# The masked experts' stage, regrouped over eight batches and five engines, with products of no use on TensorE at the start of the second attention

## Chip, core and metric

The kernel runs on one core of a Trainium2 chip. Its engines are TensorE (PE in the rows; PEld is its loading of weights), VectorE (DVE), ScalarE (ACT), GpSimd (POOL) and SyncE (SP), which starts the transfers. The metric is the device time of one execution in microseconds; the number that is predicted and compared is the median of several executions.

## What is computed

Two transformer layers with modulation, on 8 batches of 256 tokens of 128 channels. Layer 0 has a differential attention and a routed layer of 16 experts whose routing works across batches; layer 1 has an attention with a decay and a dense layer of eight experts and a shared one. The change touches the routed layer of layer 0 and the start of layer 1's attention.

```python
def _L0_ffn_ref(x, wg, bg, w1, b1, w2, b2, gamma, beta):
    ...
    route = masked / denom * capacity
    route_e = jnp.transpose(route, (2, 0, 1))
    max_len = S // 2
    _, seq_ids = jax.lax.top_k(route_e, max_len)
    ...
    h = jax.nn.gelu(h, approximate=False)
    out = jnp.einsum('eblf,efd->ebld', h, w2) + b2[:, None, None, :]
    outs = jnp.zeros_like(x).at[b_idx, seq_ids].add(out)
    z = x + outs
    mu = z.mean(-1, keepdims=True)
    var = ((z - mu) ** 2).mean(-1, keepdims=True)
    return (z - mu) / jnp.sqrt(var + LN_EPS) * gamma + beta
...
h = _layernorm(x, axis=-1) * (1 + ca) + sa
x = x + ga * _L0_attn_ref(h, ...)
h = _layernorm(x, axis=-1) * (1 + cb) + sb
x = x + gb * _L0_ffn_ref(h, ...)
...
h = _layernorm(x, axis=-1) * (1 + ca) + sa
x = x + ga * _L1_attn_ref(h, ...)
```

## The kernel before, in words

Each engine has its own hand-written list of instructions, in order; semaphores tie the lists together. There is no scheduler: what stands ahead on an engine's list goes first, and a wait holds up all that is behind it. The whole of x stays on the chip in `x_all`, the input of layer 0's experts in `h2t` (channels by tokens).

**First attention and its end.** A batch takes 32 heads. In the first pass of ScalarE's list behind the last batch (`b == B`) the exponential of the routing's logits for the first six batches (`exp_logits`, tile `ex`) and a load of Gelu's table (`table_for`) stand between the last copy of attention sums (`ot`) and the copy of their transposition (`ok`), from which VectorE's last steps go on.

**Routing.** TensorE makes the hidden rows of all 16 experts, `hidden(n)` for 16 tiles n, nine of them ahead of the transposition of the routing table (`HIDDEN_AHEAD`). VectorE then takes the 128 best tokens of each expert and batch in 16 rounds and ends with the masks `selb` and `sel`. Meanwhile TensorE does 34 products of ones that nobody reads (`keep_warm`, `TOPK_WARM`).

**Experts.** For each batch: TensorE spreads the mask over the hidden rows (`mask`, into banks 0 to 3), VectorE multiplies it in (`mask_hidden`, tile `hm`), TensorE sums the second layer, the bias rows and, by a product with the identity, the residual (a copy `h2c` of `h2t` made by ScalarE) into one of two banks (`ps_pv`). VectorE takes mean and variance (`zmv`), GpSimd the inverse deviation (`zrs`, a sum and a power), VectorE normalises (`zn`), GpSimd multiplies by gamma (`zg`), adds beta (`zb`) and adds into x. `experts0` is one batch of this on each engine; `over_pairs` runs the first four as a loop and the last four written out, with the first head's preparation for layer 1's batch 0 (its layer norm `xn`, transposition, `ht`, `qk`, the split `hl`, `v`) put between them in four pieces. When `hl` is ready SyncE spreads the stacked queries and keys by DMA.

**Second attention.** 16 heads for each batch; `body1` is one batch. A head is two products of scores (TensorE), a clip (VectorE), the decay (GpSimd, tile `dec`), a maximum (VectorE, `negmax`), the exponential (ScalarE, `prob`), four transpositions (TensorE), a copy (ScalarE, `probt`), and every four heads the product with v (`pv1`). The split of the last layer's weights into high and low parts stands here too: `w1_high` on ScalarE ahead of the first exponential, `w1_low` on VectorE behind the last clip of batch 0.

## Time and profile before

| | |
|---|---|
| median of 3 runs | 728.58 us (724.03 to 729.7) |
| profiled execution | 719.15 us, of it the span of instructions 717.4 us |
| mean granted TensorE clock | 0.946 of full speed |
| busy: TensorE, VectorE, ScalarE, GpSimd | 626.1, 502.4, 464.5, 340.1 us |
| first attention | up to about 255 us |
| routing | about 255 to 285.7 us |
| experts | 285.7 to 332.8 us |
| second attention | 332.8 to about 565 us |
| last layer | about 565 us to the end |

Times inside the execution count from the span's first instruction. A busy share is a mean over stages that have different limits, so the stages are read one by one. The profiled execution is 9.4 us shorter than the median of the timed ones; sums are made against its own time.

### The profile page before, as it was taken

To read this page: it belongs to the slowest core of one execution; us is meant where nothing else is said; L and a number is where in the kernel's file an instruction comes from. 1 tells how busy PE (TensorE), PEld (TensorE's weight loads), DVE (VectorE), ACT (ScalarE), POOL (GpSimd) and SP (SyncE) were. 2 spreads that over 40 slices of the span, in tenths; PEclk is the share of its full clock that TensorE was granted. 3 is DMA by queue.
4 is the path that set the end of the run, shared out by engine and by line. 5 is a ranking of instruction groups with operands and counts; after the bars stand their busy time and mean duration, and the time that the engine had idled before them with its cause. 6 is when DMAs were issued, how large, how long until landed. Compare 5 with 4: busy or idle time off the path is not lost.

```text
span 717.4 us, 14931 instructions
## 1 busy us (share of the span) xinstructions
PE 626.1 (87%) x5061; PEld 403.0 (56%) x5062; DVE 502.4 (70%) x1211; ACT 464.5 (65%) x982; POOL 340.1 (47%) x567
## 2 busy tenths in 40 slices
PE   4789899898899988866989889889898799999996
PEld 2444444444444533755656556556565566988885
DVE  3668988988989468564778988988987221754456
ACT  2158888888888775013878889889899667033320
POOL 4253656766764510465657877877787100000000
PEclk9859999999999999995879999999999889999999
DMA  8313413422422000002102012012010000000000
GB/s 328 93 26 96 104 45 91 116 48 76 117 52 71 26 1 0 1 0 59 44 16 61 23 37 60 16 46 60 16 45 2 0 1 1 8 9 16 8 8 15
DMA packets 20301, 33.08 MB, mean 46 GB/s; under 512 B 4778, under 2 KB 12371, under 8 KB 20100
## 3 DMA queue, kind: packets, MB, share of 16 engines
q1 hardware_dynamic: 20196, 32.12, 16.5%
q8 instruction: 41, 0.67, 0.4%
q14 instruction: 32, 0.26, 0.1%
q0 software_dynamic: 32, 0.02, 0.0%
HBM read 8.95 MB, written 1.07 MB: 14 GB/s over the span
## 4 chain that ended last, share of the span: by engine, by line
PE 53%; DVE 19%; ACT 14%; issue 9%; POOL 4%; DMA 0%; DVEq 0%; POOLq 0%; ACTq 0%; SPq 0%
PE bank L1715 9%; PE bank L1660 7%; DVE negmax L984 7%; PE bank L1391 6%; PE bank L1370 5%; PE bank L1587 4%; ACT prob L830 4%; PE bank L1417 3%; PE bank L1598 3%; PE bank L1577 3%; DVE negmax L1203 2%; ACT hid L887 2%; PE bank L1406 2%; ACT probt L839 2%; DVE clip L1196 2%
## 5 line engine op out<-in xcount | busy, mean ns | idle before, releaser
L984 DVE TENSOR_REDUCE negmax<-bank 128x2 f32<-128x512 f32 x256 | 164.4, 686 | 29.0 <-PE bank L1370 27.7
L655 POOL TENSOR_TENSOR dec<-clip,w_late 128x512 f32<-128x512 f32 x128 | 139.2, 1094 | 49.8 <-DVE clip L1196 41.2
L697 ACT ACTIVATE probs<-bank 128x512 f32<-128x512 f32 x256 | 138.8, 595 | 34.9 <-PE bank L1377 33.8
L830 ACT ACTIVATE prob<-dec,negmax 128x256 f32<-128x256 f32 x256 | 116.6, 511 | 16.4 <-DVE negmax L1203 15.4
L1196 DVE TENSOR_SCALAR clip<-bank 128x512 f32<-128x512 f32 x128 | 87.1, 680 | 32.0 <-PE bank L1577 30.0
L1587 PE MATMUL bank<-w_early,prob 128*128 128x128 f32 x512 | 86.8, 294 | 14.8 <-ACT prob L830 14.5
L887 ACT ACTIVATE hid<-bank,w_late 128x512 f32<-128x512 f32 x72 | 49.4, 687 | 66.8 <-PE bank L1660 65.7
L1391 PE MATMUL bank<-probs,v 128*32 128x256 f32 x1024 | 83.4, 398 | 6.7 <-ACT ot L703 6.4
L1203 DVE TENSOR_REDUCE negmax<-dec 128x2 f32<-128x512 f32 x128 | 86.3, 675 | 0.0
L1370 PEld LDWEIGHTS bank<-stack 32*128 32x128 f32 x512 | 41.5, 194 | 72.9 <-DVE negmax L984 57.7
L839 ACT ACTIVATE probt<-bank 128x512 f32<-128x512 f32 x128 | 75.8, 593 | 10.1 <-PE bank L1587 10.0
L1370 PE MATMUL bank<-stack 32*128 32x256 f32 x512 | 68.1, 342 | 16.0 <-DVE negmax L984 14.8
L1587 PEld LDWEIGHTS bank<-w_early,prob 128*128 128x128 f32 x512 | 55.5, 144 | 35.6 <-ACT prob L830 23.1
L1577 PE MATMUL bank<-stack 32*128 32x256 f32 x256 | 66.1, 341 | 5.6 <-DVE clip L1196 2.9
L1715 PE MATMUL bank<-w_late,hid 128*128 128x128 f32 x576 | 67.6, 275 | 0.8 <-ACT hid L887 0.8
L1715 PEld LDWEIGHTS bank<-w_late,hid 128*128 128x128 f32 x576 | 66.1, 191 | 2.6 <-ACT hid L887 1.2
L1377 PE MATMUL bank<-stack 32*128 32x256 f32 x512 | 66.3, 336 | 0.1
L1660 PE MATMUL bank<-stack,w1s 128*128 128x512 f32 x216 | 64.3, 437 | 1.7 <-ACT hid L887 0.3
L1577 PEld LDWEIGHTS bank<-stack 32*128 32x128 f32 x256 | 39.2, 192 | 33.8 <-issue 20.0
L1660 PEld LDWEIGHTS bank<-stack,w1s 128*128 128x128 f32 x216 | 38.8, 201 | 24.0 <-ACT hid L887 17.5
L1310 DVE SCALAR_TENSOR_TENSOR acc<-bank,w,acc 128x128 f32<-128x128 f32 x112 | 39.3, 351 | 4.0
L1377 PEld LDWEIGHTS bank<-stack 32*128 32x128 f32 x512 | 39.5, 188 | 3.9 <-ACT probs L697 3.1
(225 smaller groups left out, 904.1 us busy)
## 6 DMA issues: line engine op xcount, KB each, us to landing
stack<-hl SPq DMA_DIRECT2D x96, 128.0 KB
stack<-hl SPq DMA_DIRECT2D x128, 64.0 KB, 2.1
w_late<-in_late SPq DMA_DIRECT2D x1, 3379.0 KB, 15.0
tabs<-table_rows SPq DMA_DIRECT2D x8, 256.0 KB, 3.2
tabs<-table_rows SPq DMA_DIRECT2D x8, 128.0 KB, 3.4
out<-x_all SPq DMA_DIRECT2D x8, 128.0 KB, 1.9
w_early<-in_early SPq DMA_DIRECT2D x1, 960.0 KB, 5.9
x_all<-in_x SPq DMA_DIRECT2D x1, 896.0 KB, 7.2
```

The source lines that it names most:

```text
L655: gp.tensor_tensor(dec[:, u % 4, :], clip[:, u % 2, :], wl("decay"), ALU.mult).then_inc(c_mul, 1)
L697: nc.scalar.activation(probs[:, r % 2, j, :], ps_t[n % 3][:, :], ACT.Exp, scale=SCALE0).then_inc(s_exp, 1)
L830: ins = nc.scalar.activation(prob1[:, h % 2, t * T:(t + 1) * T], dec[:, h % 4, t * T:(t + 1) * T], ACT.Exp, bias=negmax1[:, h % 4, t:t + 1])
L984: nc.vector.tensor_reduce(negmax[:, g, w, :, j], ps_s[n % 3][:, :].rearrange("p (t k) -> p t k", t=NT), AX.X, ALU.max, negate=True).then_i ...
L1196: nc.vector.tensor_scalar(clip[:, u % 2, :], ps_a[u % 2][:, :], -CLAMP / SCALE1, CLAMP / SCALE1, ALU.max, ALU.min).then_inc(c_clip, 1)
L1370: ins = mm(ps_s[(n + i) % 3][:, half_a], stack[rows, ka % SLOTS, 0, w, tok], stack[rows, ka % SLOTS, 1, w, :], start=True, stop=True)
L1377: ins = mm(ps_t[(mm_ + i) % 3][:, half_a], stack[rows, kb % SLOTS, 1, w, tok], stack[rows, kb % SLOTS, 0, w, :], start=True, stop=True)
L1391: ins = mm(ps_o[32 * j:32 * j + 32, w * T:(w + 1) * T], v32[:, t, J * g + j, :], probs[:, r % 2, j, t * T:(t + 1) * T], start=(t == 0), st ...
L1577: ins = mm(ps_a[h % 2][:, t * T:(t + 1) * T], stack1[rows_j, g, 0, t * 128:(t + 1) * 128], stack1[rows_j, g, 1, :], start=True, stop=True)
L1587: ins = nc.tensor.transpose(ps_b[h % 2][:, k * T + t * 128:k * T + (t + 1) * 128], prob1[:, h % 2, t * T + k * 128:t * T + (k + 1) * 128], ...
L1660: ins = mm(ps_b[n % 2][:, :], w1s[:, wp, cols], h4s[:, q % 2, xp, :], start=(wp + xp == 0), stop=(wp == 1))
L1715: mm(o, hid[:, q % 2, f, tok], wl("w2b", f * C, C), start=(f % 2 == 0), stop=(f % 2 == 1 and f >= 2))
```

## The change

- The residual leaves the second half of each sum: `residual(b)` starts the sum straight from `h2t`. For batches 0 to 3 it runs ahead of the 30 products of no use (34 before) while VectorE still picks tokens; for 4 to 7 ahead of their own sums. Each batch has its own half bank (`ps_z`), some of them used twice, with waits on `s_zn`.
- The masks of two batches are made ahead, and TensorE makes the mask of batch b+2 behind the sum of batch b.
- Normalising moves from VectorE to ScalarE (`z_normalise`), with scale `zrs` and bias `znm`, minus mean times inverse deviation; GpSimd makes `znm` with two small products more for each batch. GpSimd does gamma and beta of batch b-1 behind the inverse deviation of batch b (`z_affine`). The sum into x moves from GpSimd to VectorE, two batches late (`z_into_x`).
- All eight batches are written out. The pieces of layer 1's preparation stand ahead of batches 3 to 7 instead of 4 to 7.
- The split of the last layer's weights: the high part goes to ScalarE behind the routing, with the load of Exp's table after it; the low part to GpSimd, in nine pieces of 256 columns, ahead of the experts.
- `exp_logits` goes from step 10 to step 8 of that pass of ScalarE, Gelu's table to step 12, behind the copy `ok`. `HIDDEN_AHEAD` is 8.
- On TensorE six products of no use stand between the last sum and the first scores, and two in each of the first ten heads of batch 0 (`idle_work`, into bank 5).

```diff
-HIDDEN_AHEAD = 9
+HIDDEN_AHEAD = 8
...
-TOPK_WARM = 34
+TOPK_WARM = 30
+RESIDUAL_AHEAD = 4
...
+        ps_z = [banks[i][:, 0:T] for i in (4, 5, 7, 6, 4, 5, 7, 4)]
...
-        def over_pairs(eng, body, ahead):
-
-
-            with eng.Fori(0, B // 2 - 2) as pair:
-                for i in range(2):
-                    body(2 * pair + i, i)
-            for b in range(B - 4, B):
-                ahead(-1, [range(0, 2), range(2, 4), range(4, 6), range(6, H)][b - (B - 4)])
-                body(b, b % 2, last=(b == B - 1))
+        ahead = {3: range(0, 2), 4: range(2, 4), 5: range(4, 6), 6: range(6, 9), 7: range(9, H)}
...
-            def experts0(b, i, last=False):
+            def z_inverse(b):
+                i = b % 2
                 gp.wait_ge(s_zmv, b + 1)
                 gp.tensor_tensor(zrs[:, i, :], zmv[:, i, :, 1], eps_c[:, :], ALU.add).then_inc(s_zeps, 1)
+                gp.tensor_tensor(znm[:, i, :], zmv[:, i, :, 0], minus[:, :], ALU.mult)
                 gp.wait_ge(s_zeps, b + 1)
                 gp.tensor_tensor(zrs[:, i, :], zrs[:, i, :], half[:, :], ALU.pow).then_inc(s_zrs, 1)
-                gp.wait_ge(s_zn, b + 3)
+                gp.wait_ge(s_zrs, b + 1)
+                gp.tensor_tensor(znm[:, i, :], znm[:, i, :], zrs[:, i, :], ALU.mult).then_inc(s_znm, 1)
+
+            def z_affine(b):
+                i = b % 2
+                gp.wait_ge(s_zn, b + 1)
                 gp.tensor_tensor(zg[:, i, :, :], zn[:, i, :, :], tabs[:, ds(b), 2, :].broadcast_to([128, NT, C]),
                                  ALU.mult).then_inc(s_zg, 1)
                 gp.wait_ge(s_zg, b + 1)
+                ge(gp, s_zx, b - 1)
                 gp.tensor_tensor(zb[:, i, :, :], zg[:, i, :, :], tabs[:, ds(b), 3, :].broadcast_to([128, NT, C]),
                                  ALU.add).then_inc(s_zb, 1)
-                gp.wait_ge(s_zb, b + 1)
-                gp.tensor_tensor(x_all[:, ds(NT * b, NT), :], x_all[:, ds(NT * b, NT), :], zb[:, i, :, :],
-                                 ALU.add).then_inc(s_zx, 1)
...
+            def w1_low():
+
+                gp.wait_ge(f_w1h, 1)
+                for f in range(0, NF1, 2):
+                    cols = slice(f * 128, f * 128 + 256)
+                    ins = gp.tensor_tensor(w1s[:, 1, cols], wl("w1b")[:, cols], w1s[:, 0, cols].bitcast(F32), ALU.subtract)
+                ins.then_inc(f_w1l, 1)
+
+            gp.memset(minus[:, :], -1.0).then_inc(s_setg, 1)
+            w1_low()
+            gp.wait_ge(s_setg, 5)
+            for b in range(B):
+                body1(-1, ahead.get(b, ()))
+                z_inverse(b)
+                if b >= 1:
+                    z_affine(b - 1)
+            z_affine(B - 1)
...
-                    if b == B and p == 10:
+                    if b == B and p == 8:
                         exp_logits(0, EARLY_TILES, 1)
+                    if b == B and p == 12:
                         table_for(ACT.Gelu)
...
+            def w1_high():
+
+                act.wait_ge(s_rt, 1)
+                nc.scalar.activation(w1s[:, 0, :], wl("w1b"), ACT.Copy).then_inc(f_w1h, 1)
+
+            w1_high()
+            table_for(ACT.Exp)
...
+            def z_normalise(b):
+                i = b % 2
+                act.wait_ge(s_znm, b + 1)
+                ge(act, s_zg, b - 1)
+                for t in range(NT):
+                    ins = nc.scalar.activation(zn[:, i, t, :], ps_z[b][:, t * C:(t + 1) * C], ACT.Identity,
+                                               scale=zrs[:, i, t:t + 1], bias=znm[:, i, t:t + 1])
+                ins.then_inc(s_zn, 1)
+
+            for b in range(B):
+                body1(-1, ahead.get(b, ()))
+                z_normalise(b)
...
+            def z_moments(b):
+                i = b % 2
...
+                    ins = nc.vector.bn_stats(zst[:, i, t, :], ps_z[b][:, t * C:(t + 1) * C])
...
+                ge(dve, s_znm, b - 1)
...
-                dve.wait_ge(s_zrs, b + 1)
-                for t in range(NT):
-                    ins = nc.vector.tensor_scalar(zn[:, i, t, :], ps_pv[i][:, t * C:(t + 1) * C],
-                                                  zmv[:, i, t, 0:1], zrs[:, i, t:t + 1], ALU.subtract, ALU.mult)
-                ins.then_inc(s_zn, 1)
+
+            def z_into_x(b):
+                dve.wait_ge(s_zb, b + 1)
+                nc.vector.tensor_tensor(x_all[:, ds(NT * b, NT), :], x_all[:, ds(NT * b, NT), :], zb[:, b % 2, :, :],
+                                        ALU.add).then_inc(s_zx, 1)
...
+            mask_hidden(0)
+            mask_hidden(1)
...
-            over_pairs(dve, experts0, body1)
+            for b in range(B):
+                body1(-1, ahead.get(b, ()))
+                z_moments(b)
+                if b + 2 < B:
+                    mask_hidden(b + 2)
+                if b >= 2:
+                    z_into_x(b - 2)
+            z_into_x(B - 2)
+            z_into_x(B - 1)
...
+            def residual(b):
+
+
+                for t in range(NT):
+                    mm(ps_z[b][:, t * C:(t + 1) * C], h2t[:, T * b + t * 128:T * b + (t + 1) * 128], ident,
+                       start=(t == 0), stop=False)
+
             for n in range(HIDDEN_AHEAD, 16):
                 hidden(n)
+            pe.wait_ge(s_ot, 4 * B)
+            for b in range(RESIDUAL_AHEAD):
+                residual(b)
             for _ in range(TOPK_WARM):
-                keep_warm(ps_m[0], 512)
...
-            def experts0(b, i, last=False):
-                if not last:
-                    mask(b + 1, 1 - i)
+            def experts0(b):
+                i = b % 2
                 pe.wait_ge(s_hm, b + 1)
-                pe.wait_ge(s_h2c, b + 1)
-                pe.wait_ge(s_zn, b + 1)
+                if b >= RESIDUAL_AHEAD:
+                    pe.wait_ge(s_zn, [1, 2, 3, 5][b - RESIDUAL_AHEAD])
+                    residual(b)
                 for t in range(NT):
-                    o = ps_pv[i][:, t * C:(t + 1) * C]
+                    o = ps_z[b][:, t * C:(t + 1) * C]
+                    tok = slice(t * 128, (t + 1) * 128)
                     for f in range(NF0):
-                        mm(o, hm[:, i, f, t * 128:(t + 1) * 128], wl("w2", f * C, C), start=(f == 0), stop=False)
-                    mm(o, sel[:, t * 128:(t + 1) * 128], b2m[:, ds(b), :].rearrange("p a c -> p (a c)"),
-                       start=False, stop=False)
-                    ins = mm(o, h2c[:, i, t * 128:(t + 1) * 128], ident, start=False, stop=True)
+                        mm(o, hm[:, i, f, tok], wl("w2", f * C, C), start=False, stop=False)
+                    ins = mm(o, sel[:, tok], b2m[:, b, :], start=False, stop=(t == NT - 1))
                 ins.then_inc(s_z, 1)
-
+                if b + 2 < B:
+                    mask(b + 2)
...
+                if b == 0 and r == 0:
+                    pe.wait_ge(s_zn, B)
...
+                    if b == 0 and u < 10:
+                        idle_work(2)
...
-            mask(0, 0)
-            over_pairs(pe, experts0, body1)
-            pe.wait_ge(s_zn, B + 2)
-
+            def idle_work(n):
+
+                for _ in range(n):
+                    keep_warm(ps_pv[1], 512)
+
+            mask(0)
+            mask(1)
+            for b in range(B):
+                if b == 5:
+                    pe.wait_ge(s_zn, 4)
+                body1(-1, ahead.get(b, ()))
+                experts0(b)
+
+            pe.wait_ge(s_zn, 6)
+            idle_work(6)
             run_loop(pe, body1, past=2, started=True, last=before_last1)
```

On GpSimd, in the experts, rows of two neighbouring batches in a row: `zrs` is the inverse deviation, `znm` the new bias, `zg` and `zb` gamma and beta. Before:

```order
L622 TENSOR_TENSOR zrs<-zmv,eps_c 128x2
L624 TENSOR_TENSOR zrs<-zrs,half 128x2
L626 TENSOR_TENSOR zg<-zn,tabs 128x256
L629 TENSOR_TENSOR zb<-zg,tabs 128x256
L632 TENSOR_TENSOR x_all<-x_all,zb 128x256
L622 TENSOR_TENSOR zrs<-zmv,eps_c 128x2
```

Now:

```order
L618 TENSOR_TENSOR zrs<-zmv,eps_c 128x2
L619 TENSOR_TENSOR znm<-zmv,minus 128x2
L621 TENSOR_TENSOR zrs<-zrs,half 128x2
L623 TENSOR_TENSOR znm<-znm,zrs 128x2
L628 TENSOR_TENSOR zg<-zn,tabs 128x256
L632 TENSOR_TENSOR zb<-zg,tabs 128x256
L618 TENSOR_TENSOR zrs<-zmv,eps_c 128x2
```

Two small products come in, the sum into `x_all` goes, and gamma and beta are those of the batch before.

On TensorE, from the last batch's sums into the first heads (`hm` masked hidden rows, `stack` scores, `prob` transpositions, `idle_rows` products of no use). Before:

```order
L1563 MATMUL bank<-w_late,hm 128x128 x4
L1564 MATMUL bank<-b2m,sel 128x128
L1566 MATMUL bank<-w_early,h2c 128x128
L1563 MATMUL bank<-w_late,hm 128x128 x4
L1564 MATMUL bank<-b2m,sel 128x128
L1566 MATMUL bank<-w_early,h2c 128x128
L1577 MATMUL bank<-stack 128x256 x10
L1587 MATMUL bank<-w_early,prob 128x128 x4
L1412 MATMUL bank<-w_early,xn 128x128 x2
```

Now:

```order
L1675 MATMUL bank<-wrec,ht 128x128 x2
L1566 MATMUL bank<-w_early,h2t 128x128 x2
L1599 MATMUL bank<-w_late,hm 128x128 x4
L1600 MATMUL bank<-b2m,sel 128x128
L1599 MATMUL bank<-w_late,hm 128x128 x4
L1600 MATMUL bank<-b2m,sel 128x128
L1370 MATMUL bank<-idle_rows 128x512 x6
L1612 MATMUL bank<-stack 128x256 x2
L1370 MATMUL bank<-idle_rows 128x512 x2
L1612 MATMUL bank<-stack 128x256 x2
L1370 MATMUL bank<-idle_rows 128x512 x2
L1612 MATMUL bank<-stack 128x256 x2
L1370 MATMUL bank<-idle_rows 128x512 x2
```

The residual (`h2t`) stands ahead of the sum, and pairs of idle products stand behind each head's scores.

On VectorE, from the last batch's moments to the first clips (`zst` and `zmv` moments, `clip` the scores' clip). Before:

```order
L1221 TENSOR_TENSOR hl<-bank,hl 128x256 x2
L1154 BN_STATS zst<-bank 128x6 x2
L395 MEMSET spare 128x1
L1159 BN_AGGR zmv<-zst 128x2 x2
L1163 TENSOR_SCALAR zn<-bank,zmv,zrs 128x128 x2
L1196 TENSOR_SCALAR clip<-bank 128x512
L1174 BN_STATS stats_0<-x_all 128x6 x2
```

Now:

```order
L1186 TENSOR_TENSOR x_all<-x_all,zb 128x256
L1175 BN_STATS zst<-bank 128x6 x2
L390 MEMSET spare 128x1
L1181 BN_AGGR zmv<-zst 128x2 x2
L1186 TENSOR_TENSOR x_all<-x_all,zb 128x256 x3
L1217 TENSOR_SCALAR clip<-bank 128x512
L1195 BN_STATS stats_0<-x_all 128x6 x2
```

Normalising is gone, and three sums into `x_all` stand ahead of the first clip.

## Rows read from the trace of the kernel before

**Rows 1.** PE, PEld, DVE, ACT, POOL busy, granted clock (1.00: 2.4 GHz), experts.
```profile
300.00:310.00 10.00, 6.76 (x56) 6.13 (x56) 6.21 (x25) 1.00 (x3) 6.98 (x12) 1.00 0.00 0
```
**Rows 2.** The same view, two microseconds each, around the low clock.
```profile
320.00:322.00 2.00, 0.00 (x0) 0.00 (x0) 0.46 (x5) 0.54 (x2) 1.68 (x4) 1.00 0.02 4
322.00:324.00 2.00, 0.68 (x3) 0.69 (x4) 1.26 (x4) 0.00 (x0) 1.24 (x2) 0.65 0.00 0
346.00:348.00 2.00, 2.00 (x12) 1.41 (x12) 1.39 (x3) 0.80 (x3) 0.61 (x1) 0.88 0.00 0
```
**Rows 3.** Timeline, end of the first attention: start, duration, engine, line, instruction.
```profile
252.96 0.63 PE L1406 MATMUL bank<-w_early,ot 128*128 128x128 f32 x4 [0.81 <-ACT ot L703]
253.08 1.28 ACT L770 ACT_TABLE_LOAD   x1
...
254.48 0.26 ACT L710 ACTIVATE ok<-bank 128x144 f32<-128x144 f32 x1
```
**Rows 4.** Timeline, the routing's transposition.
```profile
268.03 0.49 DVE L1126 SCALAR_TENSOR_TENSOR rt<-pick,den 128x128 f32<-128x128 f32 x2
...
268.87 0.38 PE L1535 MATMUL bank<-w_early,rt 128*128 128x128 f32 x2
```
**Rows 5.** Timeline of VectorE, end of the routing; GpSimd and VectorE in the experts.
```profile
285.43 0.29 DVE L1139 TENSOR_SCALAR sel<-route 128x256 f32<-128x256 f32 x1
...
293.43 0.19 POOL L622 TENSOR_TENSOR zrs<-zmv,eps_c 128x2 f32<-128x2 f32 x1 [31.23 <-DVE zmv L1159]
...
302.31 0.19 POOL L622 TENSOR_TENSOR zrs<-zmv,eps_c 128x2 f32<-128x2 f32 x1
302.59 0.70 POOL L624 TENSOR_TENSOR zrs<-zrs,half 128x2 f32<-128x2 f32 x1
...
306.75 0.19 POOL L622 TENSOR_TENSOR zrs<-zmv,eps_c 128x2 f32<-128x2 f32 x1
```
**Rows 6.** Groups of GpSimd's instructions in the experts: busy us, mean ns | idle before.
```profile
L626 POOL TENSOR_TENSOR zg<-zn,tabs 128x256 f32<-128x256 f32 x8 | 5.8, 730 | 7.2 <-DVE zn L1163 7.2
...
L624 POOL TENSOR_TENSOR zrs<-zrs,half 128x2 f32<-128x2 f32 x8 | 5.6, 698 | 0.6
...
L622 POOL TENSOR_TENSOR zrs<-zmv,eps_c 128x2 f32<-128x2 f32 x8 | 1.6, 194 | 37.2 <-DVE zmv L1159 37.2
```
**Rows 7.** Timeline of VectorE, heads 0, 5, 6, 7 and 8 of the second attention.
```profile
332.83 0.69 DVE L1196 TENSOR_SCALAR clip<-bank 128x512 f32<-128x512 f32 x1 [0.59 <-PE bank L1577]
...
341.37 0.69 DVE L1196 TENSOR_SCALAR clip<-bank 128x512 f32<-128x512 f32 x1 [0.19 <-PE bank L1577]
...
343.14 0.69 DVE L1196 TENSOR_SCALAR clip<-bank 128x512 f32<-128x512 f32 x1 [0.48 <-PE bank L1577]
...
346.62 0.69 DVE L1196 TENSOR_SCALAR clip<-bank 128x512 f32<-128x512 f32 x1 [2.19 <-PE bank L1577]
...
347.82 0.68 DVE L1196 TENSOR_SCALAR clip<-bank 128x512 f32<-128x512 f32 x1
```
**Rows 8.** Timeline, split of the last layer's weights, next to GpSimd.
```profile
357.76 2.28 POOL L655 TENSOR_TENSOR dec<-clip,w_late 128x512 f32<-128x512 f32 x2 [0.92 <-DVE clip L1196]
...
359.38 3.07 DVE L1251 TENSOR_TENSOR w1s<-w_late,w1s 128x2304 fp32r<-128x2304 f32 x1
...
362.38 0.68 DVE L1196 TENSOR_SCALAR clip<-bank 128x512 f32<-128x512 f32 x1
```
**Rows 9.** Timeline of VectorE, clips of batch 1, first clips of batches 2 and 3.
```profile
373.79 0.69 DVE L1196 TENSOR_SCALAR clip<-bank 128x512 f32<-128x512 f32 x1 [2.35 <-PE bank L1577]
...
377.26 0.69 DVE L1196 TENSOR_SCALAR clip<-bank 128x512 f32<-128x512 f32 x1 [2.19 <-PE bank L1577]
...
391.37 0.69 DVE L1196 TENSOR_SCALAR clip<-bank 128x512 f32<-128x512 f32 x1 [0.76 <-PE bank L1577]
...
418.65 0.69 DVE L1196 TENSOR_SCALAR clip<-bank 128x512 f32<-128x512 f32 x1 [0.76 <-PE bank L1577]
```
**Rows 10.** Timeline, products of no use ahead of the experts.
```profile
275.87 7.29 PE L1346 MATMUL bank<-idle_rows 128*128 128x512 bf16 x33
```

41 lines of the change are left out of this document (11 added, 30 removed).

## The prediction

> **What bounds the kernel now.** I read the windows of busy time first, to find stages in which no engine is full, then the timeline of the stage that the change rebuilds, then the head of the second attention, where the granted clock falls.
>
> In the middle of the experts TensorE is busy 6.76 us of 10, VectorE 6.21, GpSimd 6.98, ScalarE 1.00, at the full clock of 2.4 GHz [rows 1]. Nobody is full: the stage is a circle of waits. One batch takes 306.75 - 302.31 = 4.44 us on GpSimd [rows 5], and the groups show why: before each `zg` GpSimd waits for VectorE's normalising, 7.2 us in eight batches, while VectorE in turn had waited for GpSimd's power [rows 6]. From the end of the mask `sel` (285.72) to the first clip of the second attention (332.83) it takes 47.1 us [rows 5, 7].
>
> Then the clock. After a stretch in which TensorE has nothing to do (0.00 of 2.00 us) the granted clock goes to 0.65 on the way to 0.50, that is to 1.2 GHz, and full speed is back only near 347 us [rows 2]. At the low clock a head takes 343.14 - 341.37 = 1.77 us and the head with the projections 3.48; at the full clock the next takes 1.20. The rows name TensorE as what VectorE waited for [rows 7]. Batch 0 takes 362.38 - 332.83 = 29.55 us, batch 1 28.99, batch 2, which has more work (batch 0's finish), only 27.28 [rows 7 to 9]. In batch 0 there is also the split of the weights, 3.07 us on VectorE with the next clip behind it [rows 8]; in batch 1 two waits for TensorE of 2.35 and 2.19 us [rows 9].
>
> **The change part by part.**
>
> *Ahead of the experts.* ScalarE's copy `ok` starts at 254.48, though TensorE's transposition was over at 252.96 + 0.63 = 253.59; a table load stood between [rows 3]. The load goes behind the copy, worth up to 0.9 us. What is late next is TensorE's row of hidden products, which the same load delays through Gelu; I take 0.6, bounds 0 and 0.9. The routing table was ready at 268.52 and was transposed at 268.87 [rows 4]; one hidden product fewer ahead of it gives back up to 0.35, I take 0.3. Together 0.9.
>
> *The weights' split.* The high part and Exp's table move to ScalarE's time behind the hidden rows, the low part to GpSimd, which before was idle for 31.23 us up to its first variance [rows 5]. Nine pieces of 256 columns at about 0.73 (as `zg`, same width [rows 6]) are 6.6 us; started near 282.5 they end near 289.5, before the first variance is due. If the cover is gone, the excess falls on the first batches one for one. VectorE's last mask steps (0.29 us each [rows 5]) now run beside GpSimd: 0 to 0.7 us each in turn waiting for one of those pieces; I charge 0.3.
>
> *The experts.* GpSimd is the fullest engine and its list sets the beat. Per batch: variance 0.19, power 0.70 and two small products like the first, 2 x 0.19, then `zg` and `zb` at 0.73 [rows 6]: 2.73, and six hand-overs within the engine of up to 302.59 - 302.31 - 0.19 = 0.09 [rows 5], of which I take 0.07: 3.15 us in place of 4.44. The normalising that it waited for is now asked for a batch later, so that wait goes. TensorE loses the residual's two products of six for the first four batches and stays under its present 3.0 us per batch (6.76 in 10 us, at 4.44 per batch); VectorE swaps 0.73 of normalising for a sum into x and has no round trip left.
>
> The first full batch of that list is batch 1. In the old kernel the first variance came at 293.43 with TensorE at the low clock for part of it [rows 5]; now two batches should be through at 293.7, because the residual stands ready and the pause before the masks is shorter (extra fill of 16 passes against 4 products at 7.29/33 = 0.22 us [rows 10]). Then seven batches at 3.15 give 315.8; the inverse deviation of layer 1's first norm, 0.2 + 0.7 with hand-overs, 1.0; gamma and beta of the last batch 1.6; and one gap that I cannot hide: ahead of batch 6 VectorE's split of `hl` waits for a chain through TensorE, ScalarE and VectorE, for which I charge 2.3. That is 320.7, and with the last sum into x the first clip stands at 321.2.
>
> One resource is new: VectorE's sums into x run while GpSimd works without pause. The nearest row is the split of the weights: GpSimd's decay ran to 357.76 + 2.28 = 360.04, VectorE's instruction began at 359.38 and took 3.07, so it ended at 362.45, as if it had got going only when GpSimd was done [rows 8]. A sum of 256 columns takes perhaps 0.4 (a clip of 512 takes 0.69 [rows 7]). If each of the seven sums in this stretch holds GpSimd up for so long, the first clip comes at 324.0; if none does, at 321.2. I take the middle, 322.4. With 0.9 from ahead and 0.3 lost at the mask that is 321.8, a gain of 11.0 on 332.83.
>
> The page "SBUF — State Buffer" of the Trainium skill, section "SBUF: two separate sides", has a rule that speaks against this move: a VectorE instruction with two SBUF inputs and a GpSimd instruction that reads SBUF exclude each other for the whole of an instruction. The trace agrees where it can be seen, with the 0.66 us by which the split had to wait [rows 8]. By that rule the clip would come at 324.0, and the kernel 1.6 us later than I forecast.
>
> *The first heads.* Taking the 3.07 us of the split away leaves batch 0 at 26.5. The waits for TensorE in [rows 7], 0.19 + 0.48 + 2.19, bound what the low clock costs at 2.9; I take 2.0 and have 24.5 for a batch 0 at the full clock. The idle products cost 20 x 0.22 = 4.4 us of TensorE, 8.8 at the low clock. In the first four heads TensorE has only scores and waits anyway, so they cost nothing; in heads 4 to 9 there are 12, 2.6 us, of which I charge half, since a head at 1.20 us leaves TensorE a little room [rows 7]. The six ahead of the first scores lie in the wait for the first clip. But there is too little to fill that wait: behind TensorE's last sum come moments, inverse deviation, normalising, gamma and beta and the sum into x, about 0.8 + 1.4 + 0.8 + 1.6 + 0.4 = 5.0 us, while the six products last 1.3 us and two heads of scores with their pairs under 2; then both score banks are full until the first clip is over, some 3 us later. [rows 2] show the clock falling after such a pause, so I expect it to fall here and, with idle pairs filling every head, to come back some heads sooner than before. For that stretch I charge 2.5, bounds 0 and 5 (three heads at 1.77 + 0.88 in place of 1.20, and a step of projections). Batch 0: 24.5 + 1.3 + 2.5 = 28.3, a gain of 1.3, bounds -1.5 and +3.8.
>
> *Batch 1.* The split is no longer ahead of it, and with that pause the later fall of the clock goes. It is worth at least 28.99 - 27.28 = 1.7 and at most the two waits of 4.5 [rows 9]; I take 3.0, as batch 2 carries more work.
>
> *Sum.* 11.0 + 1.3 + 3.0 = 15.3 us. On the profiled execution, 719.15, that gives 703.9; on the median, 728.58, it gives 713. I assume that the 9.4 us between the two stay as they are.
>
> **The rivals.**
>
> *The clock holds.* If six products and the pairs bridge the pause, batch 0 takes 25.8 and the gain there is 3.8: 710.8. With the experts at their short bound as well, 709.6. For it speaks that TensorE is denser through the whole stage; against it the 3 us before the first clip.
>
> *Collisions and a long fall.* VectorE's sums and GpSimd's list hold each other up to the full bound (324.0, 1.6 lost), the first idle pairs run at the low clock (batch 0 at 31.0, 2.7 lost) and batch 1 gives only 1.7: the gain is 9.4 - 1.5 + 1.7, so 719.
>
> *Nothing gained in the experts.* If TensorE ran the stage at 1.2 GHz, its 3.0 us of products per batch would be near 6, longer than the old beat of 4.44, and the regrouping would not show. What stays is 3.07 and batch 1: about 723. Against it: the clock was 1.00 in the old stage with a sparser TensorE [rows 1].
>
> *Slower.* The idle pairs stand on TensorE's list ahead of the work. If the clock falls in the pause and stays low through batches 0 and 1, each of the first ten heads takes 1.77 + 0.88 = 2.65 instead of the old mean of 29.55/16 = 1.85, 8 us more; the 16 heads of batch 1 go at 1.77 to 3.48 [rows 7] instead of a mean of 28.99/16 = 1.81, at 2.4 some 9 us more. Against the 11.0 won up to the first clip and the 3.07 of the split that is 732, slower than before by 0.4%, and by over 1% when the fall lasts into batch 2. It decides where the low clock lasts longer than about 45 us. For it: full speed took from 323 to 347 us to come back [rows 2]. Against: idle products only add to what TensorE does then.
>
> **How the numbers follow.** Forecast 0.55; the clock holds 0.2; collisions and a long fall 0.13; nothing gained 0.07; slower 0.05. The predicted time is the forecast's, 713. The range takes in the clock that holds with every bound on its good side (0.9 + 11.6 + 3.8 + 4.5 = 20.8, 708, and some 3 us by which medians of three differ: 705) and collisions (719, and 3 more: 722). Under 1%, 7.3 us, a measurement of this kernel can hardly tell a change from none; faster by more than that means under 721.3, which forecast, clock and most of the collisions give: 0.84. Slower by over 1% only in the worst part of the last case, 0.04; the rest, 0.12, is no change.
>
> **What would show it.** In the changed trace GpSimd's `zrs` rows should stand 3.1 to 3.6 us apart in batches 1 to 5, the first clip near 322, ScalarE's table load gone from the second attention's first exponential, and no instruction of 3 us on VectorE at the end of batch 0. The granted clock should dip just before or in the first heads and be full again by head 8. Batch 0 should take 26 to 30 us by its clips, batch 1 about 26. I am wrong if the beat of the experts stays over 4 us (then another engine than GpSimd holds it), or if the low clock lasts beyond head 10.

## The result and the profile after

The changed kernel took 704.28 us (median of 4 runs, 700.53 to 709.12), the kernel before, beside it, 726.31 (4 runs, 723.81 to 729.70): a ratio of 0.9698, 95% interval 0.962 to 0.9775. That is faster, and 0.7 us below the lower end of the range, 705; the forecast was 713. The comparisons leave disturbed runs out. A second measurement (below) gave 703.62 against 721.97, ratio 0.9765, 0.971 to 0.982.

The two profiled executions differ by 719.15 - 703.72 = 15.4 us; the sum in the prediction was 15.3. So the total of the profiled execution came out as summed and the median did not, and both have to be explained.

The windows of the changed kernel (PE, PEld, DVE, ACT, POOL busy, granted clock, DMA), which answer to [rows 1, 2]:

```profile
284.00:290.00 6.00, 3.17 (x18) 2.64 (x18) 4.15 (x7) 0.00 (x0) 4.38 (x7) 0.73 0.01 3
290.00:296.00 6.00, 6.00 (x40) 5.72 (x40) 2.14 (x8) 0.81 (x2) 1.19 (x4) 0.70 0.00 0
300.00:310.00 10.00, 8.95 (x77) 8.31 (x76) 7.55 (x31) 2.88 (x7) 8.96 (x20) 1.00 0.01 2
320.00:322.00 2.00, 0.14 (x1) 0.00 (x0) 0.93 (x1) 0.01 (x1) 1.92 (x3) 1.00 0.40 98
...
324.00:326.00 2.00, 1.78 (x6) 0.62 (x4) 1.98 (x4) 0.15 (x1) 1.92 (x4) 0.57 0.28 66
326.00:330.00 4.00, 4.00 (x13) 2.46 (x12) 3.92 (x6) 1.99 (x5) 3.14 (x4) 0.50 0.00 0
...
348.00:350.00 2.00, 2.00 (x9) 1.45 (x10) 1.96 (x8) 2.00 (x6) 1.72 (x3) 0.54 0.41 101
350.00:354.00 4.00, 4.00 (x25) 2.18 (x24) 1.68 (x4) 1.80 (x5) 1.76 (x4) 0.50 0.03 8
```

In the middle of the experts GpSimd and TensorE are now busy 8.96 and 8.95 us of 10, where [rows 1] had 6.98 and 6.76: the circle of waits is gone there and both engines are nearly full. At the start of the stage the clock is low for a while (0.73, then 0.70). TensorE still pauses before the first heads (0.14 of 2.00 us), and the clock falls behind the pause. It falls once more at 348 us, in batch 1, where no stall stands any more.

The timeline of ScalarE at the end of the first attention, against [rows 3]: the table load now stands behind the copy `ok`. The first row is the last copy of attention sums.

```profile
252.33 0.60 ACT L719 ACTIVATE ot<-bank 128x512 f32<-128x512 f32 x1 [0.76 <-PE bank L1415]
...
253.73 0.29 ACT L726 ACTIVATE ok<-bank 128x144 f32<-128x144 f32 x1 [0.81 <-PE bank L1430]
254.04 1.28 ACT L787 ACT_TABLE_LOAD   x1
```

The timeline of VectorE at the end of the routing, against [rows 4, 5]:

```profile
267.28 0.49 DVE L1147 SCALAR_TENSOR_TENSOR rt<-pick,den 128x128 f32<-128x128 f32 x2
...
284.19 0.82 DVE L1159 TENSOR_SCALAR selb<-route 128x256 bf16<-128x256 f32 x1
285.05 0.69 DVE L1160 TENSOR_SCALAR sel<-route 128x256 f32<-128x256 f32 x1
```

The last `ot` and `selb` of the kernel before, from its timelines:

```profile
252.22 0.60 ACT L703 ACTIVATE ot<-bank 128x512 f32<-128x512 f32 x1 [1.01 <-PE bank L1391]
...
285.10 0.29 DVE L1138 TENSOR_SCALAR selb<-route 128x256 bf16<-128x256 f32 x1
```

The timeline of GpSimd, from the split of the weights to the last batch's gamma, against [rows 5]:

```profile
282.08 6.29 POOL L687 TENSOR_TENSOR w1s<-w_late,w1s 128x256 fp32r<-128x256 f32 x9 [20.85 <-ACT w1s L832]
...
293.67 0.19 POOL L618 TENSOR_TENSOR zrs<-zmv,eps_c 128x2 f32<-128x2 f32 x1 [5.30 <-DVE zmv L1181]
...
296.74 0.19 POOL L618 TENSOR_TENSOR zrs<-zmv,eps_c 128x2 f32<-128x2 f32 x1 [1.81 <-DVE zmv L1181]
299.44 0.19 POOL L618 TENSOR_TENSOR zrs<-zmv,eps_c 128x2 f32<-128x2 f32 x1
303.28 0.19 POOL L618 TENSOR_TENSOR zrs<-zmv,eps_c 128x2 f32<-128x2 f32 x1
306.34 0.19 POOL L618 TENSOR_TENSOR zrs<-zmv,eps_c 128x2 f32<-128x2 f32 x1
...
317.81 0.28 POOL L618 TENSOR_TENSOR zrs<-zmv,eps_c 128x2 f32<-128x2 f32 x1 [0.72 <-DVE zmv L1181]
...
320.61 0.72 POOL L628 TENSOR_TENSOR zg<-zn,tabs 128x256 f32<-128x256 f32 x1
```

The routing table was ready 0.75 us sooner than in [rows 4], and `selb` began 0.91 us sooner (284.19 against 285.10). Counted from the last `ot`, within each execution, it is 31.86 against 32.88 us, 1.02 us less. Then `selb` took 0.82 and `sel` 0.69 us beside GpSimd's nine pieces, so that `sel` ended at 285.74; before it was 285.72 [rows 5]. A beat of GpSimd's list is 306.34 - 303.28 = 3.06 us in place of 4.44; the seven beats are 3.07, 2.70, 3.84 (with the inverse deviation of layer 1's first norm in it), 3.06, 3.46, 4.43 and 3.58 us. From the first `zrs` to the last it takes 24.14 us; before, 330.50 - 293.43 = 37.07.

The first clip of batches 0, 1 and 2 and two waits in batches 0 and 1, against [rows 7 to 9]:

```profile
322.57 0.68 DVE L1217 TENSOR_SCALAR clip<-bank 128x512 f32<-128x512 f32 x1
...
334.38 0.69 DVE L1217 TENSOR_SCALAR clip<-bank 128x512 f32<-128x512 f32 x1 [1.03 <-PE bank L1612]
...
347.79 0.68 DVE L1217 TENSOR_SCALAR clip<-bank 128x512 f32<-128x512 f32 x1
...
353.22 0.69 DVE L1217 TENSOR_SCALAR clip<-bank 128x512 f32<-128x512 f32 x1 [2.32 <-PE bank L1612]
...
375.94 0.69 DVE L1217 TENSOR_SCALAR clip<-bank 128x512 f32<-128x512 f32 x1 [0.77 <-PE bank L1612]
```

The first clip came 332.83 - 322.57 = 10.26 us earlier. Batch 0 took 347.79 - 322.57 = 25.22 us (29.55 before), batch 1 28.15 (28.99 before). Later batches take 27.28 to 27.30 in both.

### The profile page after: what moved, and what is told of

It reads as the page before. It is cut to its first block, busy times and chain, and to the rows that moved or that the text cites. A ratio compares the mean times of both kernels' runs of the same rounds, so it can differ in the third digit from the quotient of the medians.

```text
span 701.9 us, 14923 instructions
## 1 busy us (share of the span) xinstructions
PE 623.7 (89%) x5081; PEld 400.2 (57%) x5084; DVE 498.0 (71%) x1201; ACT 467.2 (67%) x991; POOL 343.9 (49%) x585
## 3 DMA queue, kind: packets, MB, share of 16 engines
HBM read 8.95 MB, written 1.07 MB: 14 GB/s over the span
## 4 chain that ended last, share of the span: by engine, by line
PE 54%; DVE 18%; ACT 15%; issue 8%; POOL 3%; DMA 0%; ACTq 0%; DVEq 0%; SPq 0%; POOLq 0%
PE bank L1765 9%; PE bank L1699 7%; DVE negmax L1005 7%; PE bank L1415 6%; PE bank L1394 6%; PE bank L1622 5%; ACT prob L846 4%; PE bank L1441 3%; PE bank L1612 3%; PE bank L1635 3%; ACT probt L855 2%; PE bank L1430 2%; ACT hid L903 2%; DVE clip L1217 2%; DVE negmax L1224 2%
## 5 line engine op out<-in xcount | busy, mean ns | idle before, releaser
L655 POOL TENSOR_TENSOR dec<-clip,w_late 128x512 f32<-128x512 f32 x128 | 139.2, 1093 | 46.8 <-DVE clip L1217 37.7
L1217 DVE TENSOR_SCALAR clip<-bank 128x512 f32<-128x512 f32 x128 | 87.2, 681 | 29.2 <-PE bank L1612 28.1
L1622 PEld LDWEIGHTS bank<-w_early,prob 128*128 128x128 f32 x512 | 55.0, 143 | 31.2 <-ACT prob L846 18.3
```

Of the source, the lines that this page charges most:

```text
L655: gp.tensor_tensor(dec[:, u % 4, :], clip[:, u % 2, :], wl("decay"), ALU.mult).then_inc(c_mul, 1)
L1217: nc.vector.tensor_scalar(clip[:, u % 2, :], ps_a[u % 2][:, :], -CLAMP / SCALE1, CLAMP / SCALE1, ALU.max, ALU.min).then_inc(c_clip, 1)
L1622: ins = nc.tensor.transpose(ps_b[h % 2][:, k * T + t * 128:k * T + (t + 1) * 128], prob1[:, h % 2, t * T + k * 128:t * T + (k + 1) * 128], ...
```

## The experiments

One table serves them all. It is read from the timeline of VectorE in each profile: the end of `sel`, the time from there to the first clip of the second attention ("experts"), and batches 0 to 2 from first clip to first clip. The first column of numbers is the time of that same execution. Every later batch takes 27.3 us in every row, but for two of 28.2 (after_split_back2 and after_low_later) and one of 29.8 (after_low_later2), each in batch 3. No run takes the regrouping of the experts apart (residual ahead of the sums, normalising on ScalarE, the sum into x on VectorE), so what each part of it carries is not shown. The other two parts, each alone in the kernel before, leave the stage at 44.4 us (split) and 49.6 us (idle products), where the change as a whole brings it to 36.8.

| kernel, execution | us | `sel` ends | experts | batch 0 | batch 1 | batch 2 |
|---|---|---|---|---|---|---|
| before, first profile | 719.15 | 285.7 | 47.1 | 29.6 | 29.0 | 27.3 |
| before_again1 | 720.14 | 287.6 | 46.8 | 29.2 | 27.5 | 28.0 |
| before_again2 | 724.71 | 291.3 | 47.5 | 29.5 | 27.5 | 28.1 |
| before_again3 | 719.98 | 287.2 | 46.9 | 29.3 | 27.5 | 28.0 |
| before_again4 | 717.34 | 284.0 | 47.1 | 29.6 | 27.4 | 28.1 |
| before_again5 | 728.73 | 296.0 | 46.9 | 29.4 | 27.5 | 28.0 |
| before_idle | 732.72 | 296.4 | 49.6 | 29.0 | 28.6 | 28.1 |
| before_split | 716.11 | 289.7 | 44.4 | 27.4 | 26.0 | 27.3 |
| changed, first profile | 703.72 | 285.7 | 36.8 | 25.2 | 28.2 | 27.3 |
| after_again | 701.69 | 283.5 | 36.9 | 25.3 | 28.2 | 27.3 |
| after_look | 700.09 | 282.0 | 36.8 | 25.2 | 28.2 | 27.3 |
| after_no_idle | 704.52 | 287.8 | 34.2 | 25.6 | 27.6 | 28.1 |
| after_filled_pause | 705.40 | 288.6 | 34.2 | 27.4 | 26.0 | 28.2 |
| after_split_back | 716.12 | 291.2 | 34.5 | 31.2 | 28.9 | 27.3 |
| after_split_back2 | 714.33 | 289.2 | 34.5 | 31.1 | 28.8 | 28.3 |
| after_low_later | 716.67 | 294.3 | 34.2 | 25.3 | 32.6 | 28.3 |
| after_low_later2 | 704.06 | 283.3 | 34.6 | 27.7 | 26.0 | 29.5 |

### Where the base's extra microseconds lie

My theory for the miss was that the profiled execution of the kernel before was one of its short ones, and the three timed ones were long. Five more profiles of the unchanged kernel were to tell it from a fixed gap between profiled and timed executions.

> The kernel before, unchanged, profiled once more. Theory A (the 7 us that the medians show beyond the profiles were in the base: the profiled execution of before was one of its short ones, and what varies is how long TensorE stays at 1.2 GHz): another profiled execution has a span of 720 to 728, and what it has more than the first lies in stretches of low clock, not in the experts' circle of waits. Theory B (a fixed gap between profiled and timed executions): the span is again 717.4 within 1.

> The same once more, for the spread. Theory A: a span that differs from the first two by 2 us or more, with the difference in the stretches of low clock. Theory B: 717.4 within 1.

> The kernel before, unchanged, a third look. Theory A: the granted clock between 239 and 260 us decides the group: where it is 1.00 up to 250 us, the last mask step ends at 285.5 to 288 us and the execution takes 717 to 721; where it is 0.50 there, the mask ends 4 to 11 us later and the execution takes 723 to 733. Rival B: a long execution with 1.00 there, or a short one with 0.50.

> The kernel before, unchanged, a fourth look. Theory A as in the third: 1.00 up to 250 us goes with 717 to 721, 0.50 with 723 to 733. Rival B: the two do not go together.

> The kernel before, unchanged, a fifth look. Theory A as in the third: 1.00 up to 250 us goes with 717 to 721, 0.50 with 723 to 733. Rival B: the two do not go together.

In 47 more executions of the kernel before, these five among them, 27 took 716.8 to 722.0 us and 20 took 722.8 to 728.8; the median is 721.2. The times alone leave hardly a gap between the two groups. Which it is, the profile shows ahead of everything that the change touches. The windows of the first profile:

```profile
239.00:250.00 11.00, 10.31 (x110) 6.24 (x111) 4.12 (x43) 8.75 (x19) 5.77 (x10) 1.00 0.01 3
250.00:260.00 10.00, 7.96 (x46) 3.34 (x46) 5.72 (x19) 6.80 (x14) 1.07 (x2) 1.00 0.01 2
```

And of before_again5, whose execution took 728.73 us:

```profile
239.00:250.00 11.00, 11.00 (x75) 7.17 (x78) 0.73 (x5) 5.33 (x11) 6.89 (x12) 0.55 0.05 15
250.00:260.00 10.00, 9.91 (x68) 4.87 (x64) 3.39 (x38) 5.15 (x10) 0.00 (x0) 0.50 0.00 0
```

At the end of the first attention the granted clock is 1.00 in one and 0.55, then 0.50, in the other, and VectorE, which waits for TensorE there (8.2 us at one instruction, 3.0 in the first profile), falls from 4.12 + 5.72 us of work in these 21 us to 0.73 + 3.39. `sel` ends 10.3 us later (296.0 against 285.7), and the execution is 728.73 - 719.15 = 9.6 us longer. The other profiles fit: at 1.00 up to 250 us 720.14, 719.98 and 717.34, at 0.53 (before_again2) 724.71. The span of the first of the five, 718.4 us, missed theory A's 720 to 728 and lay within theory B's 1 us; the second, 722.9, and the fifth, 726.9, rule theory B out. Theory A stands. What makes the clock fall there is open: TensorE was as busy ahead of it in both (4.36 of 5 us and 3.69 of 4 from 230 to 239 us in before_again5, 4.52 and 3.89 in the first profile).

### The changed kernel again

> The changed kernel itself once more, beside more runs of the kernel before on the same chip. Theory A (the change is worth what the two profiled executions differ by, 15.5 us; the rest of the 22 us between the first medians was the scatter of the kernel before, whose low-clock stretches come and go): ratio 0.975 to 0.982, a gain of 13 to 18 us, and a median of 703 to 708 where the kernel before has 721. Theory B (the changed kernel is really 22 us faster, because its low-clock stretches are shorter on average): ratio 0.968 to 0.971.

> The changed kernel, unchanged, one more look. Theory A: as in the kernel before, full clock up to 250 us goes with 700 to 705, 0.50 there with 706 to 717. Rival B (the changed kernel's gain is partly that this stretch is rarer): full clock, which alone decides nothing. First clip 34 to 37 us behind the end of sel, batches 0 to 2 together 80.5 to 82.

703.62 us (6 runs, 701.69 to 709.08) against 721.97: ratio 0.9765, interval 0.971 to 0.982, so theory A, some 17 us. The other profiled execution took 700.09. In all three profiles of the changed kernel the clock is full from 239 to 260 us. Of its eleven executions three took over 706 (706.78, 709.08, 709.12). Whether the early low clock is rarer in it than the 20 of 47 in the kernel before, eleven executions can't tell; that stays open. All three profiles show the same stages to 0.1 us, the fall in batch 1 with them.

### The idle products

```diff
 def idle_work(n):
-    for _ in range(n):
+    for _ in range(0):
         keep_warm(ps_pv[1], 512)
```

> The changed kernel without the 26 products of no use at the start of the second attention. Theory (they only shorten a fall of the clock that comes anyway): the first clip stays at 322.6 within 1, batch 0 goes from 25.2 to 26.5 to 28, so 1 to 3 us longer than the changed kernel, 0.974 of before. Rival (they are most of the gain, since without them the low clock lasts into batch 1): 5 to 10 us longer, 0.98 or more of before.

The changed kernel without them: 707.71 us (4 runs), ratio 0.9817, interval 0.9712 to 0.9921, which overlaps with the changed kernel's. In the trace the first fall lasts twice as long. Its windows:

```profile
318.00:321.00 3.00, 0.00 (x0) 0.00 (x0) 0.84 (x1) 0.81 (x2) 2.76 (x6) 1.00 0.40 94
321.00:335.00 14.00, 10.39 (x33) 7.17 (x34) 10.64 (x22) 6.17 (x14) 9.48 (x12) 0.52 0.11 28
```

0.52 for 14 us, where the changed kernel is low for some 7. Yet batch 0 is 25.6 us against 25.2, and batches 0 to 2 together 81.3 against 80.7. So by the stages the idle products are worth about 0.6 us: less than the 1 to 3 us expected, with batch 0 below the 26.5 to 28 expected, and far from the rival's 5 to 10. The interval of the ratio takes in the theory's 0.974 and the rival's 0.98 and tells nothing. That the products shorten the fall is not shown: after_low_later2 (below), which has them, is low as long, in this window of its profile,

```profile
318.00:331.00 13.00, 12.39 (x37) 7.22 (x38) 9.73 (x19) 6.33 (x14) 8.81 (x11) 0.50 0.09 21
```

and so are both profiles with the split put back (0.50 from 327 to 340 and from 325 to 338 us).

The same 26 products in the kernel before:

```diff
+                    if b == 0 and u < 10:
+                        idle_work(2)
...
+            idle_work(6)
             run_loop(pe, body1, past=2, started=True, last=before_last1)
```

> The kernel before with only the 26 products of no use put in at the same places. Theory: batch 0 of the second attention gains 1 to 2 us from an earlier return of the clock, batch 1 is as before since the split of the weights still stalls it: 0.995 to 1.0. Rival (the products are most of the gain): 0.985 or less. Third (they stand in the way): 1.003 or more.

725.52 us (10 runs), ratio 1.0052, interval 1.0012 to 1.0092: that is the third theory, they stand in the way. The profiled execution has the low clock near 245 us as well, so its stages and not its total are to be read. Batch 0 is 29.0 us against 29.2 to 29.6, but the stage of the experts takes 49.6 us against 46.8 to 47.5. One row of TensorE and one of VectorE show where:

```profile
342.82 2.43 PE L1346 MATMUL bank<-idle_rows 128*128 128x512 bf16 x6 [2.69 <-DVE zn L1163]
...
346.01 0.69 DVE L1196 TENSOR_SCALAR clip<-bank 128x512 f32<-128x512 f32 x1 [3.25 <-PE bank L1577]
```

The six products behind the last sum run as the clock falls, and the first scores wait for them: the first clip waits 3.25 us, where it was 0.59 [rows 7]. In the changed kernel the six end before the first clip is due, as forecast: no wait stands at it.

Then the pause itself was filled, with 16 products in place of two behind head 1:

```diff
-                        idle_work(2)
+                        idle_work(16 if u == 1 else 2)
```

> The changed kernel with 16 idle products in place of two behind the scores of head 1, so that TensorE's pause before the first clip (320.1 to 323.3 us in the changed kernel's trace, idle 3.17 us, the granted clock at 0.57 just behind it) is filled: 14 more at 0.22 us are 3.1 us. Theory A (that pause makes the clock fall): the granted clock stays at 1.00 from 324 to 332, the first clip stays at 322.6, batch 0 takes 23 to 24 us by its clips in place of 25.2, and the time is 1 to 2 us below the changed kernel. Rival B (the clock falls there or a little later whatever TensorE does, and a fall left out here comes later): a low stretch of 6 to 8 us still stands somewhere in batches 0 and 1, batch 0 and 1 together take 52 to 54 us as in the changed kernel (25.2 and 28.2), and the time is the same within 1 us.

Its windows from the old pause on:

```profile
318.00:324.00 6.00, 5.84 (x28) 2.50 (x26) 2.69 (x8) 0.81 (x2) 4.59 (x9) 1.00 0.41 101
324.00:330.00 6.00, 3.88 (x20) 1.92 (x19) 5.98 (x12) 1.90 (x5) 5.06 (x7) 0.96 0.11 25
330.00:336.00 6.00, 5.78 (x17) 3.81 (x18) 2.63 (x5) 4.35 (x10) 3.29 (x5) 0.50 0.00 1
```

And one clip of its timeline of VectorE:

```profile
336.82 0.69 DVE L1217 TENSOR_SCALAR clip<-bank 128x512 f32<-128x512 f32 x1 [2.84 <-PE bank L1612]
```

TensorE is busy 5.84 of 6 us in the old pause, and the clock holds through the first heads (0.96); in the eight other profiles of the changed kernel and its variants it falls at most 2 us behind the first clip. Then, from 330 to 336, it is 0.50 all the same, behind heads in which TensorE is busy 3.88 of 6 us with no pause over 1.04 us. There stand the heads with projections, in which VectorE waits for TensorE (2.84 us at one clip), and batch 0 takes 27.4 us; in exchange batch 1 takes 26.0, with no fall. Batches 0 to 2 together take 81.6 us against 80.7, and the time is 702.69 us, ratio 0.9721 (0.9666 to 0.9776): the same. Rival B, to the letter. The price of a low stretch hangs on the heads that it hits: the first heads are VectorE's, the ones with projections TensorE's.

### The split of the weights

Alone in the kernel before, moved as the change moves it (`w1_low` to GpSimd ahead of the experts, `w1_high` to ScalarE behind the hidden rows, both functions as in the change's diff):

```diff
+            w1_low()
...
+            w1_high()
+            table_for(ACT.Exp)
...
-            run_loop(act, body1, past=2, first=w1_high, started=True, last=before_last1)
+            run_loop(act, body1, past=2, started=True, last=before_last1)
...
-            run_loop(dve, body1, past=2, aside=w1_low, started=True, last=before_last1)
+            run_loop(dve, body1, past=2, started=True, last=before_last1)
```

> The kernel before with the split of the last layer's weights alone moved as the change moves it: high part and Exp's table on ScalarE behind the hidden rows, low part in nine pieces on GpSimd ahead of the experts; experts and first heads as before. My step: 3.07 us go from VectorE at the end of batch 0, and up to 0.9 us come in at selb and sel. Theory A: batch 0 takes 26.2 to 26.8 us by its clips in place of 29.2 to 29.6 in three profiles of the kernel before, the stretch from the end of sel to the first clip stays at 46.8 to 47.5, so 2 to 3 us faster, ratio 0.996 to 0.998, which the times can hardly tell. Rival B (the freed end of batch 0 brings the next low-clock stretch forward, as the changed kernel's batch 1 has one without the split's stall): batch 0 short by 3, batch 1 longer by 1 to 2 than the 27.5 that two of three profiles of the kernel before show, so at most 1 to 2 us in sum.

716.94 us (10 runs), ratio 0.9952, interval 0.9902 to 1.0001: 3.5 us by the ratio, a little over theory A's 2 to 3, and not clear of none. `selb` and `sel` took 0.64 and 0.69 us here too. Batch 0 is 27.4 us, 2 us shorter than in the six profiles of the unchanged kernel and not 3, since a second low stretch (0.50 from 350 to 353 us) makes a clip wait that did not wait so before:

```profile
353.51 0.69 DVE L1207 TENSOR_SCALAR clip<-bank 128x512 f32<-128x512 f32 x1 [1.93 <-PE bank L1583]
```

Batches 0 to 2 together are 80.8 us against 84.8 to 85.8. The experts are some 2.5 us shorter: their last beat is 6.74 us by GpSimd's `zrs` rows (331.82 - 325.08), where the first profile of the kernel before has 330.50 - 320.86 = 9.64, with TensorE at the low clock from 323 us on [rows 2]:

```profile
320.86 0.19 POOL L622 TENSOR_TENSOR zrs<-zmv,eps_c 128x2 f32<-128x2 f32 x1
...
330.50 0.20 POOL L622 TENSOR_TENSOR zrs<-zmv,eps_c 128x2 f32<-128x2 f32 x1 [5.49 <-DVE zmv L1159]
```

Here the fall came only at 336. Whether the moved split put it there or chance did, one profile can't tell.

The reverse, the split put back into the changed kernel:

> The changed kernel with the split of the last layer's weights put back where it was: the high part on ScalarE ahead of the first exponential of the second attention, the low part as one VectorE instruction of 3.07 us at the end of batch 0; no load of Exp's table ahead. My step was: the split costs 3.07 us in batch 0, and without GpSimd's nine pieces beside them selb and sel take 0.29 us each again (0.82 and 0.69 in the changed kernel's trace). Theory A: selb and sel at 0.29, experts begin 0.9 us earlier, the first clip 0.4 to 0.9 earlier, batch 0 at 28.3 to 29 in place of 25.2, in sum 2 to 3 us slower than the changed kernel. Rival B (the split hides in the low-clock stretch of batch 0 or in a wait of batch 1, and what the change gains in batch 0 is something else): batch 0 at 25 to 26.5, in sum no slower than the changed kernel, or faster by the 0.9.

> A second look at the changed kernel with the split put back. In the first, batch 0 took 31.2 us, of which 3.07 are the split; the other 3 us over the changed kernel's 25.2 stood in two waits for TensorE at the low clock (1.34 and 2.87 us). Theory A (those 3 us are chance, a low-clock stretch that starts at another moment in each execution): with a low stretch as short as the changed kernel's, batch 0 takes 28.0 to 28.8; with another such as the first look, about 31; batches 0 to 2 together 83.5 to 87.5. Rival B (the split or ScalarE's high part itself lengthens the low clock): again 31 or more.

712.89 us (4 runs, 702.88 to 716.12; ratio 0.979, 0.9697 to 0.9884) and 714.33. Both profiles have the early low clock (0.50 from 238 to 258 and from 236 to 256 us), ahead of all that this edit touches, so again the stages are to be read. The timeline of VectorE in the second:

```profile
288.55 0.29 DVE L1148 TENSOR_SCALAR selb<-route 128x256 bf16<-128x256 f32 x1
288.88 0.29 DVE L1149 TENSOR_SCALAR sel<-route 128x256 f32<-128x256 f32 x1
...
338.42 0.69 DVE L1206 TENSOR_SCALAR clip<-bank 128x512 f32<-128x512 f32 x1 [2.82 <-PE bank L1606]
...
351.84 3.08 DVE L1269 TENSOR_TENSOR w1s<-w_late,w1s 128x2304 fp32r<-128x2304 f32 x1
```

Without GpSimd beside them `selb` and `sel` are back at 0.29 us. The split costs its 3.08 us in full, and batch 0 is 31.1 and 31.2 us. That is what rival B asked for. What comes on top of the split is a low stretch over the projections, with the same wait (2.82 us) that the filled pause shows without any split there (2.84), and 27.4 + 3.1 = 30.5; after_low_later2, low as long and with no split there, has 27.7, and 27.7 + 3.1 = 30.8. So such a stretch does not need the split. Whether the split makes it likelier, two profiles can't tell. That ScalarE's high part, 2.1 us, and the table load delay the first exponential adds to it; how much, no run separates.

### GpSimd's pieces behind the first mask

```diff
             def w1_low():
+                gp.wait_ge(s_mask, 1)
                 gp.wait_ge(f_w1h, 1)
```

> The changed kernel with one wait more: GpSimd's nine pieces of the weights' low part begin only when TensorE has made the first mask, so behind VectorE's selb and sel and not beside them. Theory A (selb and sel take 0.82 and 0.69 us in place of 0.29 because GpSimd reads SBUF beside them): both at 0.29, the experts' first mask 0.9 us earlier; GpSimd's pieces run from about 286 to 292.5, just before the first variance is due, so the first clip comes at 321.6 to 322.2 and the time is 0.4 to 0.9 us shorter. Rival B (the pieces then stand beside VectorE's masked products or in front of the first variance and cost there what they cost here): hm of 0.62 us each become longer, or the first zrs starts behind the last piece at 293 or later, and the first clip comes at 322.6 or later.

> A second measurement of the changed kernel with GpSimd's pieces behind the first mask. In the first, selb and sel took 0.29 us each and the stretch from the end of sel to the first clip 34.2 us, as in two kernels that kept the pieces beside sel, but three of its six runs lay at 715 and three at 702 to 709. Theory A (the two groups are executions with and without a low-clock stretch near 245 us, ahead of all that the edit touches, and the edit is worth 0.4 to 0.9 us): runs again between 701 and 717 with the lower group at 701 to 703; the share of long ones is chance, and near a third as in the kernel before; ratio 0.971 to 0.979. Rival B (the edit makes the long executions likelier): again half of the runs or more at 712 or over, median above 708.

`selb` and `sel` take 0.29 us each in both profiles, and the experts 34.2 and 34.6 us, as in the two kernels with the clock full there that kept the pieces beside `sel` (34.2). So the stretch ahead of the experts gains up to 0.9 us and nothing is lost behind it, though GpSimd's first `zrs` slips until the pieces are through. The times don't show it: 711.94 us (6 runs, three of them at 715 to 717), then 707.76 (704.06 to 711.62, ratio 0.9831, 0.9775 to 0.9887), which is neither theory A's 0.971 to 0.979 nor rival B's median above 708. The first profile's low clock near 245 us ends `sel` at 294.3, and low stretches lengthen batch 1 (32.6) or batches 2 and 3 (29.5, 29.8). Theory A's mechanism is shown and its gain is not; whether the edit brings these later falls or they are chance is open. No variant is shown to beat the changed kernel.

## Why the prediction was wrong, step by step

**The step that failed** is the last one: "I assume that the 9.4 us between the two stay as they are." The 9.4 us were not a fixed part of a timed execution. An execution with a low clock near 245 us is 5 to 10 us longer than the profiled one, which had none; before_again5 has it and takes 728.73 us, the median of the first three being 728.58. Those first timed executions have no profile, so that they all had the stretch is read from their times alone. That four of four were long in that session, where 20 of the 47 later ones are, would be a chance of some 3%; why is open. Over 47 executions the kernel before is worth 721.2 us, and 721.2 - 15.3 = 705.9 is 2.3 us above the 703.6 of the second measurement. These 2.3 us stay open: a mix of long and short executions with fewer long ones than in the kernel before would give them. The range took medians of three to differ by 3 us; they are draws from two groups with medians 719.5 and 726.3, some 7 us apart.

**The sum on the profiled execution** was right, 15.3 against 15.4, but two of its three terms were not. Two slips in it are small: the middle of 321.2 and 324.0 is 322.6, not 322.4, and batch 0 at its upper bound is 24.5 + 1.3 + 5 = 30.8, not 31.0.

*Ahead of the experts.* The 0.9 came: 1.02 from the last `ot` to `selb`, of it 0.86 at the copy `ok` (0.03 us behind the transposition in place of 0.89; 0.6 forecast) and the rest at the routing table's transposition (0.3 forecast). The 0.3 charged at the mask was 0.53 + 0.40 = 0.93, so nothing was left. The upper bound, 0.7 us for each, held. The page "SBUF — State Buffer" of the Trainium skill, section "SBUF: two separate sides", says that a GpSimd instruction that reads SBUF and a VectorE instruction with two SBUF inputs or in a two-port mode exclude each other for a whole instruction. The two comparisons have one input, and in which mode they run no row shows; the trace agrees with an exclusion, 0.82 and 0.69 beside GpSimd and 0.29 each without. What a comparison waits hangs on where it meets a piece: with the pieces begun just before it, `selb` takes 0.29 us in after_no_idle and 0.40 in after_filled_pause, and `sel` 0.70 in both.

*The experts.* Forecast 11.0 up to the first clip, measured 10.26; the difference is the 0.63 at the mask and 0.1. The forecast of the stage itself was 321.8 - 285.1 = 36.7 us, and 36.8 came. That is partly luck. Batch 1's first `zrs` was due 293.7 - 285.7 = 8.0 us behind `sel` and came after 296.74 - 285.74 = 11.00. A low stretch at the start of the stage, which I had not charged (the granted clock is 0.73 from 284 to 290 us and 0.70 to 296), makes 2.6 of it, as two of the variants with the clock full there take 8.4 to that row and 34.2 for the stage. From there on GpSimd's list was shorter than summed: its seven rounds, up to the last batch's `zg`, took 320.61 - 296.74 = 23.87 us against 7 x 3.15 + 1.0 + 2.3 = 25.35 and the 1.2 charged for VectorE's sums. The gap of 2.3 came as three waits for VectorE's moments, 0.50, 1.45 and 0.72 us, ahead of batches 5 to 7. The `zrs` rows of batches 1 to 5 stood 2.70 to 3.84 us apart, forecast 3.1 to 3.6.

The hold-ups by VectorE's sums are there. One of them, and GpSimd's product beside it, which alone takes 0.19 us:

```profile
303.40 0.42 DVE L1186 TENSOR_TENSOR x_all<-x_all,zb 128x256 f32<-128x256 f32 x1
...
303.43 0.45 POOL L619 TENSOR_TENSOR znm<-zmv,minus 128x2 f32<-128x2 f32 x1
```

Four such products take 0.37 to 0.45 us, 0.9 more than alone in all, far from the 2.8 of the full bound, and the first clip stands at 322.57 and not at 324.0. How much of the 0.9 the later waits for the moments hid, no run shows.

On the other side some 2.9 of the gain (9.64 against 6.74 in the last beat) is a low stretch that stood inside the old stage and stands behind the first clip now.

*Batch 0* was mis-sized: 28.3 forecast, 25.2 measured. The idle products were charged 1.3 and the low clock 2.5 on top of 24.5; measured against that 24.5, which is an estimate that no run shows, they cost 0.7 together. In the first heads VectorE is full (1.98 of 2.00 us and 3.92 of 4.00 at the low clock), so neither lengthens them much. "The clock holds" forecast nearly this time, 25.8, for the wrong reason: the clock did not hold.

*Batch 1* was mis-sized the other way: 3.0 forecast, 0.84 measured, under the lower bound of 1.7. The reason given, that "with that pause the later fall of the clock goes", is false. The fall came just behind the batch's first clip in all three profiles, without the split's stall, and VectorE waited 2.31 to 2.33 us for TensorE. The price taken was right: in the three profiles with the clock at 1.00 all through batch 1 (before_split, after_filled_pause, after_low_later2) it takes 26.0 us, and 28.99 - 3.0 = 26.0. What failed is that the fall would go. The 28.99 itself was at the long end. The low clock in batch 1 of the kernel before, in its first profile and in before_again3:

```profile
367.00:377.00 10.00, 10.00 (x44) 6.36 (x42) 5.72 (x10) 7.26 (x17) 5.21 (x7) 0.50 0.00 0
```

```profile
368.00:374.00 6.00, 6.00 (x33) 3.52 (x31) 4.56 (x8) 5.17 (x13) 4.21 (x6) 0.50 0.00 0
374.00:391.00 17.00, 16.11 (x118) 10.92 (x115) 13.30 (x24) 15.33 (x37) 12.16 (x16) 0.98 0.22 55
```

A low stretch stands there in all six profiles, but in the five later ones it is shorter and batch 1 takes 27.4 to 27.5 us (batch 2 then 28.0 to 28.1).

The two errors, 3.0 too little and 2.2 too much, nearly cancel. That the sum then fits to 0.1 us is luck: no row of the kernel before told in which batch a low stretch would stand. And [rows 2] are not one fall. The windows of the kernel before between them:

```profile
323.00:330.00 7.00, 6.29 (x28) 6.04 (x28) 0.62 (x3) 0.38 (x1) 1.85 (x3) 0.54 0.30 72
330.00:333.00 3.00, 0.50 (x4) 0.30 (x4) 1.28 (x7) 0.00 (x0) 1.57 (x3) 0.97 0.39 99
333.00:346.00 13.00, 9.26 (x29) 6.47 (x30) 9.69 (x19) 9.65 (x16) 10.23 (x14) 0.50 0.08 21
```

The clock was back (0.97) for 3 us. The slower rival's support, that "full speed took from 323 to 347 us to come back", was a misreading of rows that left this stretch out.

## What to carry to other kernels

Before a sum is set on a median, it pays to see whether the profiled execution and the timed ones belong together: a granted clock that differs in a stretch far from the change moves the total by more than most edits. Filling the pause ahead of a low-clock stretch did not save the stretch here; it moved. It is priced by the work that it then hits: little where another engine is the bound, and about half its length where TensorE is (the 20 us from 240 to 260 in before_again5 put the last `ot` at 261.32 in place of 252.22). Stage times from one event to another, in several profiles, told edits of 1 us apart that a ratio of medians could not.

## What was not expected of the hardware

The granted clock fell without a pause like the one before the first heads: at 240 us in some executions and not in others, with TensorE about 90% busy ahead of both, and at 330 us behind a filled pause, with TensorE busy 3.88 of the 6 us before. VectorE's two comparisons with one input in SBUF, 0.29 us alone, took up to 0.82 (`selb`) and 0.69 to 0.70 us (`sel`) beside GpSimd's products of 0.73 us each.
